# A two-layer graph kernel: slots, strips and x's transfers of the first stage ordered anew

### What is the reference?

```python
h = relu(layernorm(x))
d = adj.sum(axis=1) ** -0.5                      # row sums
x = x + ((adj * d[:, None] * d[None, :]) @ h) @ W.T
h = relu(layernorm(x))
node = h @ W1                                    # 4096x16
hw = einsum('nc,kcf->nkf', h, W2)
x = x + relu(adj @ einsum('nk,nkf->nf', node, hw) + node @ b)
```

### Which lines change?

Three slots of panels 3 and 4 change (units (4,3), (6,3), (6,4)), and the far block of panel 3 goes to slot 4. SyncE no longer waits for step 8 by name ahead of that block. Strip 7 is issued behind the far block of panel 2 in place of before it. x comes in three lots, all on SyncE's queue: tiles 28 to 31 first of all, tiles 0 to 15 where tiles 0 to 27 came, tiles 16 to 27 behind panel 4. The last place (p = 7) has no strips: three more units hold it, in slots 0, 2 and 6, with a semaphore of their own. The units of the last column chunk are loaded at other points.

```diff
--- before.py
+++ after.py
@@ -34,15 +34,19 @@
 
 UNIT_SLOT = {(1, 1): 8, (2, 1): 9, (3, 1): 10, (4, 1): 11,
              (2, 2): 12, (3, 2): 0, (4, 2): 1, (5, 2): 2,
-             (3, 3): 3, (4, 3): 4, (5, 3): 6, (6, 3): 5,
-             (4, 4): 9, (5, 4): 12, (6, 4): 7, (7, 4): 8,
+             (3, 3): 3, (4, 3): 5, (5, 3): 6, (6, 3): 7,
+             (4, 4): 9, (5, 4): 12, (6, 4): 4, (7, 4): 8,
              (5, 5): 0, (6, 5): 3, (7, 5): 10,
              (6, 6): 9, (7, 6): 11,
-             (7, 7): 12}
-
-FAR_SLOT = {1: 4, 2: 3, 3: 8}
-
-LAST_UNITS = [(1, 5), (4, 5), (0, 6), (2, 6), (6, 6), (3, 7), (5, 7), (7, 7)]
+             (7, 7): 12,
+
+             (7, 1): 0, (7, 2): 2, (7, 3): 6}
+
+FAR_SLOT = {1: 4, 2: 3, 3: 4}
+
+X_LOTS = [(28, 32), (0, 16), (16, 28)]
+
+LAST_UNITS = [(1, 5), (5, 5), (3, 7), (4, 7), (7, 7), (0, 8), (2, 8), (6, 8)]
 E = 3
 
 
@@ -168,7 +172,8 @@
         def scalar_banks(t):
             return [0, 1]
 
-        s_x = [sem(f"x_landed{i}") for i in range(2)]
+        s_x = [sem(f"x_landed{i}") for i in range(len(X_LOTS))]
+        s_last_rows = sem("last_rows_landed")
         s_w = sem("weights_landed")
         s_nat = [sem(f"natural_landed{i}") for i in range(2)]
         s_far = [sem(f"far_landed{i}") for i in range(3)]
@@ -242,6 +247,8 @@
         def strip_runs(k):
 
             p = k // G
+            if p == NM:
+                return []
             runs = [(0, p - E - 1)] if p > E + 1 else []
             return runs + ([(p, NM)] if p < NM else [])
 
@@ -331,6 +338,21 @@
                     sp.dma_start(slots[:, UNIT_SLOT[p, q], :].rearrange("p (j i) -> p j i", j=UJ),
                                  adj_u[group_at(p)][:, :, c:c + CH]).then_inc(s_panel[q % 2][i], 16)
 
+            def load_last_rows():
+                for q in range(1, NM - E):
+                    c = group_at(q) * CH
+                    sp.dma_start(slots[:, UNIT_SLOT[NM, q], :].rearrange("p (j i) -> p j i", j=UJ),
+                                 adj_u[group_at(NM)][:, :, c:c + CH]).then_inc(s_last_rows, 16)
+
+            def load_x(lot):
+                a, b_ = X_LOTS[lot]
+                sp.dma_start(xs[:, a * P:b_ * P].rearrange("p (t f) -> p t f", f=F),
+                             x_in[a * P:b_ * P, :].rearrange("(t p) f -> p t f", p=P)).then_inc(s_x[lot], 16)
+
+            def load_strips(a, b_):
+                for k in range(a, b_):
+                    load_strip(k)
+
             def load_unit(u, c):
                 sp.dma_start(unit[u].rearrange("p (j i) -> p j i", j=UJ),
                              adj_u[u][:, :, bass.ds(c, CH)]).then_inc(s_unit[u], 16)
@@ -340,38 +362,42 @@
                     if p == place:
                         load_unit(u, NM * CH)
 
+            load_x(0)
             for k in range(G):
                 load_natural(k)
                 load_strip(k)
                 if k == 1:
-                    sp.dma_start(xs[:, 0:NM * CH].rearrange("p (t f) -> p t f", f=F),
-                                 x_in[0:NM * CH, :].rearrange("(t p) f -> p t f", p=P)).then_inc(s_x[1], 16)
+                    load_x(1)
+
 
             load_far(1)
             load_panel(1)
-            for k in range(G, 2 * G):
-                load_strip(k)
+            load_strips(G, 2 * G - 1)
             sp.wait_ge(s_natsum, 2 * G)
             load_far(2)
+            load_strip(2 * G - 1)
             load_panel(2)
-            for k in range(2 * G, 3 * G):
-                load_strip(k)
+            load_strips(2 * G, 3 * G)
             sp.wait_ge(s_natsum, 3 * G)
-            sp.wait_ge(s_step, 2 * G)
             load_far(3)
             load_panel(3)
-            for k in range(3 * G, 4 * G):
-                load_strip(k)
+            load_strips(3 * G, 4 * G)
 
             sp.wait_ge(s_natsum, 4 * G)
             for q in range(4, NC):
                 sp.wait_ge(s_step, (q - 1) * G)
                 load_panel(q)
-                for k in range(q * G, (q + 1) * G):
-                    load_strip(k)
+                if q == 4:
+                    load_x(2)
+                if q < NM:
+                    load_strips(q * G, (q + 1) * G)
+                else:
+                    load_last_rows()
                 load_last_units(q - 1)
             sp.wait_ge(s_step, NM * G)
-            load_last_units(NC - 1)
+            load_last_units(NM)
+            sp.wait_ge(s_done, NM - E - 1)
+            load_last_units(NC)
 
 
             with sp.Fori(1, NC) as c:
@@ -433,15 +459,14 @@
 
         @block.scalar
         def _(act):
-            act.dma_start(xs[:, NM * CH:N].rearrange("p (t f) -> p t f", f=F),
-                          x_in[NM * CH:N, :].rearrange("(t p) f -> p t f", p=P)).then_inc(s_x[0], 16)
             act.dma_start(w_ts[:, :], w_t).then_inc(s_w, 16)
             act.dma_start(w1_raw[:, :], w1).then_inc(s_w, 16)
             act.dma_start(bs[:, :], b).then_inc(s_w, 16)
             act.wait_ge(s_const, 7)
 
             def std_x(lot):
-                n = G if lot == 0 else NM * G
+                a, b_ = X_LOTS[lot]
+                n = b_ - a
                 act.wait_ge(s_var, lot + 1)
                 nc.scalar.activation(tmp[:, 0, 0:n], tmp[:, 4, 0:n], ACT.Sqrt, bias=zero[:, 0:1]).then_inc(s_std, 1)
 
@@ -477,6 +502,8 @@
                 act.wait_ge(s_coef, G + q)
                 for t in range(G):
                     features(q * G + t, q % 2)
+                if q == 4:
+                    std_x(2)
                 if q == E + 2:
 
                     act.wait_ge(s_step, LATE)
@@ -653,14 +680,16 @@
                 return nc.vector.scalar_tensor_tensor(out=dst[:, 0:n, 1], in0=tmp[:, 1, 0:n], scalar=-0.5, in1=rstd,
                                                       op0=ALU.mult, op1=ALU.mult)
 
-            def stats_x(lot, a, b_):
+            def stats_x(lot):
+                a, b_ = X_LOTS[lot]
                 dve.wait_ge(s_x[lot], 16)
                 for t in range(a, b_):
                     v.inc(nc.vector.bn_stats(stats[:, t, :], tile(xs, t)))
                 v.wait(dve)
                 variance(stats[:, a:b_, :], b_ - a, v).then_inc(s_var, 1)
 
-            def scales_x(lot, a, b_):
+            def scales_x(lot):
+                a, b_ = X_LOTS[lot]
                 dve.wait_ge(s_std, lot + 1)
                 then(ln_scales(b_ - a, ln[:, a:b_, :], v), v)
 
@@ -717,14 +746,14 @@
                 nc.vector.tensor_tensor(coef[:, q % 2, :, 1], ln[:, a:a + G, 1], deg[:, a:a + G],
                                         ALU.mult).then_inc(s_coef, 1)
 
-            stats_x(0, NM * G, T)
-            scales_x(0, NM * G, T)
+            stats_x(0)
+            scales_x(0)
             for k in range(G):
                 first_degree(k)
                 add_strip(k)
                 if k == 1:
-                    stats_x(1, 0, NM * G)
-                    scales_x(1, 0, NM * G)
+                    stats_x(1)
+                    scales_x(1)
             def split_w2():
                 dve.wait_ge(s_w2, Q)
                 for q in range(Q):
@@ -742,6 +771,9 @@
                 if q < NM:
                     for k in range(q * G, (q + 1) * G):
                         add_strip(k)
+                if q == 4:
+                    stats_x(2)
+                    scales_x(2)
             split_w2()
 
             def leave_psum(c):
@@ -971,10 +1003,9 @@
 
 
             pe.wait_ge(s_feat, T)
+            pe.wait_ge(s_last_rows, 16 * (NM - E - 1))
             for c in range(NM):
                 for k in range(NM * G, T):
-                    if c == 0:
-                        pe.wait_ge(s_ring[k % RS], ring_landed(k))
                     ins = nc.tensor.matmul(total[c][:, :], feat[:, k, :], chunk_of(k, c), start=False, stop=k == T - 1)
                 ins.then_inc(s_done, 1)
                 if c == 1:
```

### Where does the old version spend its time?

One profiled execution on the slowest core, in us unless ns is written; L12 is line 12 of the kernel. 1 busy time (PEld: TensorE's weight loads), 2 busy tenths in 40 slices (PEclk: granted clock), 3 DMA queues, 4 the chain that ended last, 5 costly groups with the idle time before them and its releaser, 6 DMA issues.

```text
span 626.7 us, 6452 instructions
## 1 busy us (share of the span) xinstructions
PE 545.8 (87%) x1952; PEld 349.8 (56%) x1952; DVE 411.3 (66%) x737; ACT 276.5 (44%) x488; POOL 94.5 (15%) x115
## 2 busy tenths in 40 slices
PE   0095394697999999899999999897999999999997
PEld 0042141343444444446777777684777877877875
DVE  0287755857774432235667888876877877887885
ACT  0328202111010020124556767776666666666663
POOL 0000000000000000001455756688000000000000
PEclk9997698597999999999999999999999999999999
DMA  8999869597967748760000000004899999999941
GB/s 350 306 415 406 336 222 401 232 369 317 365 233 274 255 149 308 263 232 2 0 2 1 2 1 1 0 2 128 289 363 379 356 345 388 360 355 378 356 157 33
DMA packets 59867, 146.18 MB, mean 233 GB/s; under 512 B 2480, under 2 KB 7232, under 8 KB 57280
## 3 DMA queue, kind: packets, MB, share of 16 engines
q1 hardware_dynamic: 54240, 142.35, 61.6%
q10 hardware_dynamic: 5600, 3.49, 1.9%
HBM read 143.74 MB, written 2.10 MB: 233 GB/s over the span
## 4 chain that ended last, share of the span: by engine, by line
PE 66%; DMA 11%; POOL 6%; DVE 5%; SPq 4%; issue 4%; ACT 2%; POOLq 0%; DVEq 0%; ACTq 0%
PE ps L904 21%; PE ps L1020 18%; PE ps L1024 9%; DMA slots<-adj_t 7%; SPq L331 4%; PE ps L950 4%; PE ps L978 3%; DMA xs<-x 3%; POOL accs L401 3%; PE ps L896 2%; PE ps L898 2%; PE ps L897 2%; POOL accs L403 2%; PE ps L879 1%; PE ps L1012 1%
## 5 line engine op out<-in xcount | busy, mean ns | idle before, releaser
L860 DVE TENSOR_TENSOR adj_lo<-units,adj_hi 128x2048 fp32r<-128x2048 f32 x64 | 148.2, 2317 | 41.2 <-ACT adj_hi L609 41.2
L904 PE MATMUL ps<-strips,feat 128*128 128x512 f32 x248 | 122.5, 643 | 38.2 <-ACT feat L450 38.2
L609 ACT ACTIVATE adj_hi<-units 128x2048 fp32r<-128x2048 f32 x64 | 122.6, 1920 | 60.0 <-PE ps L1024 60.0
L904 PEld LDWEIGHTS ps<-strips,feat 128*128 128x128 f32 x248 | 51.2, 209 | 102.7 <-issue 94.9
L1020 PE MATMUL ps<-adj_hi,mixed_hi 128*128 128x512 f32 x256 | 101.5, 396 | 3.5 <-ACT adj_hi L609 3.5
L1020 PE MATMUL ps<-adj_hi,mixed_lo 128*128 128x512 f32 x256 | 99.9, 390 | 0.0
L401 POOL TENSOR_TENSOR accs<-accs,prods 128x512 f32<-128x512 f32 x32 | 43.3, 1354 | 336.3 <-DVE accs L802 335.9
L535 ACT ACTIVATE prods<-ps,node 128x128 f32<-128x128 f32 x256 | 69.4, 382 | 31.3 <-PE ps L898 23.9
L1024 PE MATMUL ps<-adj_lo,mixed_hi 128*128 128x512 f32 x256 | 70.9, 399 | 1.3 <-DVE adj_lo L860 1.3
L683 DVE TENSOR_TENSOR part<-part,strips 128x3072 f32<-128x3072 f32 (+6 forms) x27 | 60.3, 2232 | 17.1 <-DMA strips<-adj_t 15.7
L904 PE MATMUL ps<-slots,feat 128*128 128x512 f32 x144 | 66.5, 594 | 0.0
(11 more groups left out here) (105 smaller groups left out, 533.1 us busy)
## 6 DMA issues: line engine op xcount, KB each, us to landing
units<-adj_t SPq DMA_DIRECT2D x64, 1024.0 KB, 6.8
slots<-adj_t SPq DMA_DIRECT2D x22, 1024.0 KB, 12.3
slots<-adj SPq DMA_DIRECT2D x5, 2048.0 KB, 11.7
strips<-adj_t SPq DMA_DIRECT2D x4, 1792.0 KB, 11.9
strips<-adj_t SPq DMA_DIRECT2D x4, 1536.0 KB, 11.5
strips<-adj_t SPq DMA_DIRECT2D x8, 768.0 KB, 9.4
strips<-adj_t SPq DMA_DIRECT2D x4, 1280.0 KB, 15.1
strips<-adj_t SPq DMA_DIRECT2D x4, 1024.0 KB, 13.3
```

The source lines that it names most:

```text
L609: nc.scalar.activation(adj_hi[u % 2][:, :], unit[u], ACT.Copy).then_inc(s_hi, 1)
L860: nc.vector.tensor_tensor(adj_lo[u % 2][:, :], unit[u], adj_hi[u % 2][:, :].bitcast(F32), ALU.subtract).then_inc(s_lo, 1)
L904: ins = nc.tensor.matmul(total[c][:, :], feat[:, k, :], chunk_of(k, c), start=k == 0, stop=False)
```

### What were the times without the change?

| | before |
|---|---|
| time, median of 3 | 628.29 us |
| profiled execution, its own time | 628.66 us |
| span of the profiled execution | 626.7 us |
| TensorE (PE) busy | 545.8 us, 87% |
| VectorE (DVE) busy | 411.3 us, 66% |
| ScalarE (ACT) busy | 276.5 us, 44% |
| GpSimd (POOL) busy | 94.5 us, 15% |
| moved by DMA | 146.18 MB |
| PE busy in 0 to 20, 20 to 40, 40 to 60, 60 to 80, 80 to 100 us | 0.00, 8.26, 13.51, 9.79, 20.00 us |
| PE busy in 100 to 120, 120 to 140, 140 to 160 us | 5.76, 20.00, 16.20 us |

### What was predicted before the run?

The adjacency's transfers were taken to bound the kernel until about 150 us, TensorE afterwards. Gains of 6.2 + 3.1 + 4.6 = 13.9 us took 628.3 to 614.4 us, range 608.5 to 619.5.

### Did it help?

Run time went down by 0.95%.

| | before | after |
|---|---|---|
| time, median of 5 runs | 628.29 us (627.5 to 628.65) | 622.84 us (619.43 to 624.51) |
| ratio, 95% interval | | 0.9905 (0.9885 to 0.9924) |
| profiled execution, its own time | 628.66 us | 622.84 us |
| its span | 626.7 us | 621.1 us |
| mean granted TensorE clock of that execution | 0.966 | 0.950 |

Two more runs of the kernel before joined the three that stand above; its median and range are the same. The change makes the kernel 5.45 us faster where 13.9 us were forecast. TensorE is busy 4.8 us longer although it runs the same 1952 matmuls: part of them ran at a lower clock.

The account below looks back on a forecast made before the run.

Parts of the forecast that it names:

- The second stage shifts whole: Second stage, code unchanged: it was to start earlier by the whole first-stage gain and lose none of it.
- x ahead of everything, and 0.79 MB less ahead of panel 1: 6.2 us: Start: filling the transfer hole saves 4.2 us, fewer x bytes 1.9 us; panel 1 lands near 63.5 us, not 69.7.
- Strip 6 and the far block cover the wait for step 5: 3.1 us: Panel 2's transfers: 3.7 MB moves during the wait for the fifth row of tiles; 27.6 us instead of 30.7.
- Panel 3 gains nothing from its new slots: Panel 3's transfers: strip 11, ahead in the queue, still waits for step 8; no gain beyond the earlier shift.
- The 4.58 us gap goes: End of first stage: last rows in free slots land before TensorE wants them, removing its wait; counted as 4.6 us.
- the feared way to slower: Row sums of panels 4 to 7 held about 3 us each, start gain lost to lower clock; 632 us, slower 0.03.

### Why the direction was right and the size wrong

**Outcome.** The kernel went from 628.29 to 622.84 us, 5.45 us faster, where the prediction said 13.9 us (614.4 us, range 608.5 to 619.5). The main cause of the gain is x's first 256 KB at the head of SyncE's queue: of two changed kernels with the same throwaway matmuls in the second stage, the one with that lot alone put back on ScalarE's queue took 627.52 us and the other 622.23 us, 5.3 us apart, 4.5 us of them in the first stage. The main cause of what is missing is TensorE's clock in the second stage, which took back 4.3 us of the some 8 us missing in the profiled pair: it fell to 1.2 GHz at two waits of TensorE, 2.3 and 2.5 us long, and with throwaway matmuls inside these waits the changed kernel took 619.53 us and the kernel before 628.53 us, 9.0 us apart. The next largest part is a gap of 4.58 us that was counted whole and was worth 2.3 us.

**"The second stage shifts whole": this step failed.** The prediction put the second stage's loss at nothing, because its code did not change. The last 16 passes of the first stage came 9.9 us earlier in the profiled execution, the end of the span only 5.6 us. 1.6 us went behind the wait near 393 us and 2.2 us at the one near 429 us, both in half-clock stretches (3.4 and 6.8 us long) that the kernel before did not have in its profiled execution, although it had the same waits. With the waits filled the clock stayed full and the second stage took 353.4 us in place of 357.3 us; the kernel before took 353.0 us without the filler and 353.1 us with it. The rival, that the last column's units in their new order cost it, fell: they stayed in that order. The Trainium skill, "TensorE: Matmul & The Clock Gate", Part 1, "What's actually happening", says that the monitor's window runs free and does not restart with a kernel. These traces are in line with it, though no run shows that the place in that window is the reason: the same 2.3 us wait is followed by full clock in one kernel and by half clock in another whose work reaches it 9.5 us earlier, and runs of identical code differ; the changed kernel's five spans reached from 617.6 us (mean granted clock 0.959) to 622.7 us (0.947).

**"x ahead of everything, and 0.79 MB less ahead of panel 1: 6.2 us": right, 5.8 us, but the split was off.** The row sums of the second place, the first that wait for a panel, came 5.8 us earlier. But 5.4 us hung on the place in the queue (they begin at 73.51 us with the lot back on ScalarE's queue and at 68.16 us with x first and all else the same; x came in three lots in both). The path was as forecast: SyncE issues the third whole row of adj only after ScalarE has summed the first, for which it has to be through with x's statistics; the strip that ends the first place (strip 3) was issued at 40.83 us before, at 23.78 us with x first, and at 39.30 us with x's lot back on ScalarE's queue. The prediction took 4.2 us for the hole in the transfers and 1.9 us for the bytes; the bytes alone, with x's lot late, bring 0.2 us (73.76 to 73.51 us). Of the 5.8 us, 0.8 us was lost again at once. TensorE had idled 18.9 us ahead of these row sums, not 10.2, and it then stayed at half clock for 6.2 us from their start, not 4.6 (until 74.2 us, before until 78.4 us). The 24 passes after them took 12.64 us in place of 11.84, and the fourth row of tiles was done 5.0 us earlier (81.47 to 76.49 us).

**"Strip 6 and the far block cover the wait for step 5: 3.1 us": right, 2.5 us.** Strip 7 has to wait for the fifth row of tiles, and now it stands behind 3.7 MB that can move meanwhile. From the fourth row's end to panel 2's landing it took 29.9 us before and 27.3 us after, and 27.4 us with x's lot put back; the prediction said 27.6 us. It had taken the fourth row's end before the change at 80.6 us; it was at 81.47 us, which makes 0.9 us by itself, more than the 0.6 us missed.

**"Panel 3 gains nothing from its new slots": right.** Its row sums came 7.5 us earlier, as those of panel 2 did. With the removed wait of SyncE for the eighth row of tiles put back the kernel took 622.27 us and the far block was issued at 116.85 us, against 117.30 us: strip 11, ahead of it in the queue, waits for the eighth row anyway.

**"The 4.58 us gap goes": it went, but was worth 2.3 us; this term was mis-sized.** It was TensorE's wait for the last place's strips near 256 us, counted as 4.6 us. The chain gives the wait in full, yet TensorE had run 6 of the next block's 16 passes inside it.

**The sum.** 5.0 + 2.5 + 2.3 = 9.8 us at the end of the first stage, measured 9.9 us in the profiled pair, for 6.2 + 3.1 + 4.6 = 13.9 us forecast; the second stage then took 4.3 us back (357.3 - 353.0), for 0 forecast. That the terms add up to 0.1 us is in part luck: in three traces with the same first stage as before the last 16 passes begin at 272.1, 273.7 and 274.2 us, in four with x first at 263.2 to 264.2 us. Of the feared way to slower, VectorE or a late transfer holding the row sums of panels 4 to 7 did not come: the passes between them take 24.14 us and start 24.9 us apart in both kernels. Its other half, a lower clock after longer idling at the start, came and cost 0.8 us.

**Left open.** Why the clock fell behind these waits in the traces of the changed kernel (twice, the second time with the removed wait of SyncE put back) and not in that of the kernel before is not shown; no run moved the second stage's start alone, and only one execution of each kernel was traced. With nine throwaway matmuls placed behind the first wait instead of in it, that wait stayed open at 2.37 us, and the clock stayed full behind it in one kernel (wait ended at 394.5 us) and fell in the same kernel with x late (ended at 399.0 us). So an open wait can cost the clock and need not. The new place of strip 7 and the last rows were not undone alone; their terms are read from traces.

### What carries over to other kernels?

Look at what the whole start hangs on: here a small transfer on a second queue beside the bulk came 18 us later than at the head of the bulk's own queue. A later start of the bulk was not tried. Before counting a wait as gain, look how much of the next block was already done inside it. An earlier start moves every later short wait of TensorE as well, and the clock may fall there where it did not before: list these waits, and where a gain is to arrive whole, fill them with throwaway matmuls a little shorter than the wait, with the place checked in the timeline.

### What did the runs show of the hardware that was not expected?

- A wait of TensorE of only 2.3 us between dense matmuls was followed by 3.4 us at 1.2 GHz in the changed kernel, and by none in the kernel before. Filled with nine 512-column matmuls (2.26 us in all), none was seen in either.
- 256 KB of x landed 21.6 us after their issue on ScalarE's queue while SyncE's queue held megabytes, and 3.1 us after it at the head of SyncE's own. It is not the price of ScalarE's queue for every transfer: in the changed kernel 64 KB issued there at 0.74 us landed after 2.8 us, and 8 KB issued at 1.23 us after 8.1 us. The Trainium skill, "DMA: Bandwidth & Descriptors", section "Issuing engines are not separate DMA queues", says that transfers of all issuing engines run on the same 16 DMA engines and interleave; the numbers are in line with it.
- Runs of identical code spread by 5 us (619.43 to 624.51 us) in the changed kernel and by 2 us with the waits filled (618.07 to 620.15 us), five runs each. That this comes from the filler is not shown: the kernel before, without filler, spread by 1.2 us in one session (627.5 to 628.65 us) and by 5 us in another (627.04 to 632.11 us).
